# Row-tiled folds, an earlier first norm, column-paired expert matmuls, padded spreads and more filler matmuls in a four-layer attention and mixture kernel

### What does this kernel compute?

```python
# L0_xattn, the perceiver
lat = layer_norm(latents, ln_l_g, ln_l_b); x = layer_norm(x, ln_m_g, ln_m_b)   # x here: ctx; latents: the normed residual
q = lat @ Wq; k, v = split(concatenate([x, lat], axis=1) @ Wkv)                # 16 heads of 64
out = softmax(q @ k.T * scale) @ v @ Wout
# L0_ffn, the expert choice: each of 8 experts takes the 16 best of a batch's 64 tokens
probs = softmax(einsum('bsd,ed->bse', x, choice_w)); G, I = top_k(swapaxes(probs, -1, -2), k)
x_mlp = einsum('bekf,efd->bekd', silu(einsum('bekd,edf->bekf', x_in, w1)), w2)
out = zeros_like(x).at[b_idx, I].add(G[..., None] * x_mlp)
# L1_xattn, 16 heads of 8
attn = softmax(logits + neg) * group_prob; out = attn @ v @ wo_k + wo_b
# L1_ffn, the mixture: the best 2 of 16 experts of 64, and a shared one of 128
y = silu(xf @ wg) * (xf @ wu) @ wd; acc + y * c[:, None]; routed + shared
# the whole
x = x + _L0_xattn_ref(ctx_1024, _layernorm(x), ...)
x = x + _L0_ffn_ref(_layernorm(x), ...)
x = x + _L1_xattn_ref(_layernorm(x), ctx_1024, ctx_1024, group_prob, mask, ...)
x = x + _L1_ffn_ref(_layernorm(x), ...)
```

### Which lines change?

The folds are done head by head on 64 of the 128 rows, so that two heads lie in the two row halves of the array, and their zero padding is no longer loaded. The variance constants of the first norm are written by VectorE instead of being read from a loaded tile, and GpSimd applies half of that norm. ScalarE loads its table with an activation at its beginning. The selection matrix of the mixture and its weights are padded from 32 to 128 rows. The first expert-choice matmuls are each split in two column halves of 64. There are 65 filler matmuls behind the first 9 instead of 31. The start is cut into steps of the lists, and the lists of all four engines are new; the diff shows TensorE's.

```diff
+    G.parts = [G.sb(f"mx{half}_weight_parts", [P, HT, P // E1, E1]) for half in range(2)]
...
-    G.place("sel", [2 * E1, E1 * F1], F32, 1, stack)
+    G.place("sel", [P, E1 * F1], F32, 1, stack)
...
-    def tensor_start(self, pe):
+    def tensor_start(self, pe, k):
         G, bank = self.G, self.G.bank
-        pe.wait_ge(self.s_zero, 1)
-        for _ in range(WARM):
-            pe.matmul(bank[6][:], G.zero[:, 0:P], G.zero[:], start=True, stop=True)
-
-        def fold(r):
-            G.wait(pe, "wqk", r)
-            for k in range(2):
-                pair = 2 * r + k
-                mm = pe.matmul(bank[r][:, k * 256:(k + 1) * 256], G["wqk"][:, pair, 0, :],
-                               G["wqk"][:, pair, 1:3].rearrange("p e d -> p (e d)"), start=True, stop=True)
-            mm.then_inc(self.s_fold, 1)
-
-        fold(0)
-        fold(1)
-        self.transpose_kv(pe, 0)
-        fold(2)
-        fold(3)
-        for item in self.items[:4]:
-            self.tensor_item(pe, item)
+        if k == 0:
+            pe.wait_ge(self.s_zero, 1)
+            for _ in range(WARM):
+                pe.matmul(bank[6][:], G.zero[:, 0:P], G.zero[:], start=True, stop=True)
+        if k in (1, 2, 9, 10):
+            self.fold(pe, k - 1 if k < 3 else k - 7)
+        if k in (3, 4):
+            self.transpose_kv(pe, k - 3)
+        if 5 <= k < 9:
+            self.tensor_item(pe, self.items[k - 5])
+
+    def fold(self, pe, r):
+        G = self.G
+        pe.wait_ge(G.loaded["wqk"][r], 32)
+        if r >= 2:
+            pe.wait_ge(self.s_al, 2 * r - 2)
+        for k in range(2):
+            for e in range(2):
+                rows = slice(e * DH0, (e + 1) * DH0)
+                mm = pe.matmul(G.bank[2 * (r % 2) + e][:, k * D:(k + 1) * D], G["wqk"][rows, 2 * r + k, 0, :],
+                               G["wqk"][rows, 2 * r + k, 1 + e, :], start=True, stop=True)
+        mm.then_inc(self.s_fold, 1)
 
     def transpose_kv(self, pe, half):
         G = self.G
-        pe.wait_ge(self.s_ln, (12, 24)[half])
         if half == 0:
             G.wait(pe, "cols")
+        else:
+            pe.wait_ge(self.s_kvc, 2)
         for k in range(HB):
+            if k < 2:
+                pe.wait_ge(self.s_ln, (9, 19)[half] + k)
+            else:
+                pe.wait_ge(self.s_lnp, 2 * half + k - 1)
             mm = pe.transpose(G.bank[4][:, k * P:(k + 1) * P], G["kv"][:, half * HB + k, :], G["ident"])
...
+    def scalar_start(self, act, k):
         G = self.G
...
+        if k == 0:
+            act.wait_ge(self.s_half, 1)
+            act.activation(self.table[:], G.mhalf[:, 0:1], ACT.Exp)
+        if 1 <= k < 5 or 13 <= k < 17:
+            r = k - 1 if k < 5 else k - 9
+            act.wait_ge(self.s_fold, r // 2 + 1)
+            act.activation(self.heads(self.Ah, r), self.folded(r), ACT.Copy, scale=self.SCALE).then_inc(self.s_ah, 1)
...
-    def vector_start(self, dve):
+    def vector_start(self, dve, k):
         G = self.G
-        dve.memset(G.zero[:], 0.0).then_inc(self.s_zero, 1)
-
-        self.stats(dve, 0)
-        self.apply(dve, 0)
-        self.fold_low(dve, 0)
-        self.kv_copy(dve, 0, 1)
-        self.kv_copy(dve, 0, 0)
-        self.kv_low(dve, 0, 1)
-        self.fold_low(dve, 1)
-        self.kv_low(dve, 0, 0)
-        self.vector_item(dve, self.items[1])
-        self.vector_item(dve, self.items[3])
-        self.stats(dve, 1)
+        if k == 0:
+            dve.memset(G.zero[:], 0.0).then_inc(self.s_zero, 1)
+            for kind, (mul, add) in enumerate(((1.0, EPS), (1 + EPS, EPS * EPS))):
+                rows = slice(kind * S, (kind + 1) * S)
+                dve.memset(self.var[rows, 0:1], mul).then_inc(self.s_var, 1)
+                dve.memset(self.var[rows, 1:2], add).then_inc(self.s_var, 1)
+        if k in (1, 2):
+            self.stats(dve, k - 1)
+        if k in (3, 4):
+            self.apply(dve, k - 3)
+        if 5 <= k < 9 or 19 <= k < 23:
+            self.fold_low(dve, k - 5 if k < 9 else k - 15)
+        if 9 <= k < 13:
+            self.kv_copy(dve, (k - 9) // 2, 1 - (k - 9) % 2)
+        if 13 <= k < 17:
+            self.kv_low(dve, (k - 13) // 2, 1 - (k - 13) % 2)
+        if k in (17, 18):
+            self.vector_item(dve, self.items[2 * (k - 17) + 1])
 
...
+    @staticmethod
+    def heads(x, r):
+
+        return x[:, 4 * (r // 2):4 * (r // 2) + 4, :].rearrange("p (k e) d -> p k e d", e=2)[:, :, r % 2, :]
+
+    def folded(self, r):
+
+        return self.G.bank[r % 4][:, 0:2 * D].rearrange("p (k d) -> p k d", k=2)
 
...
     def apply(self, dve, half):
         kv = self.G["kv"]
         dve.wait_ge(self.s_rs, 2 * half + 2)
-        for b in range(half * HB, (half + 1) * HB):
+        for b in range(half * HB, half * HB + 2):
             dve.tensor_scalar(kv[:, b, :], kv[:, b, :], self.mv[:, b, 0:1], self.rstd[:, b:b + 1], ALU.subtract,
                               ALU.mult).then_inc(self.s_ln, 1)
 
...
-    def gpsimd_start(self, pool):
+    def gpsimd_start(self, pool, k):
         G = self.G
-        pool.memset(G.mhalf[:], -0.5).then_inc(self.s_half, 1)
-        pool.memset(G.ones[:], 1.0).then_inc(G.s_ones, 1)
-        G.wait(pool, "cols")
-        pool.wait_ge(self.s_half, 1)
-        pool.wait_ge(G.s_ones, 1)
-
-        def power(half):
+        if k == 0:
+            pool.memset(G.mhalf[:], -0.5).then_inc(self.s_half, 1)
+            pool.memset(G.ones[:], 1.0).then_inc(G.s_ones, 1)
+        if k in (1, 2):
+            half = k - 1
             part = slice(half * HB, (half + 1) * HB)
-            pool.wait_ge(self.s_ln, (8, 20)[half])
-
-            pool.tensor_scalar(self.ve[:, part], self.mv[:, part, 1], G.col("var_mul"), G.col("var_add"), ALU.mult,
+            if half == 0:
+                pool.wait_ge(self.s_var, 4)
+                pool.wait_ge(self.s_half, 1)
+                pool.wait_ge(G.s_ones, 1)
+            pool.wait_ge(self.s_ln, (8, 18)[half])
+            pool.tensor_scalar(self.ve[:, part], self.mv[:, part, 1], self.var[:, 0:1], self.var[:, 1:2], ALU.mult,
                                ALU.add).then_inc(self.s_rs, 1)
             pool.wait_ge(self.s_rs, 2 * half + 1)
             pool.tensor_tensor(self.rstd[:, part], self.ve[:, part], G.mhalf[:, part], ALU.pow).then_inc(self.s_rs, 1)
-
-        def wv_low(g):
-            cols = slice(g * 512, (g + 1) * 512)
-            pool.wait_ge(self.s_wvh, g + 1)
+        if k in (3, 4):
+            half = k - 3
+            pool.wait_ge(self.s_rs, 2 * half + 2)
+            for b in range(half * HB + 2, (half + 1) * HB):
+                pool.tensor_scalar(G["kv"][:, b, :], G["kv"][:, b, :], self.mv[:, b, 0:1], self.rstd[:, b:b + 1],
+                                   ALU.subtract, ALU.mult).then_inc(self.s_lnp, 1)
...
-    BANK = 6
-
-    def __init__(self, G):
-        self.G = G
+    def __init__(self, G, bank):
+        self.G, self.bank = G, G.bank[bank]
 
     def tensor(self, pe, count):
 
         zero = self.G.zero
         for _ in range(count):
-            pe.matmul(self.G.bank[self.BANK][:], zero[:, 0:P], zero[:], start=True, stop=True)
+            pe.matmul(self.bank[:], zero[:, 0:P], zero[:], start=True, stop=True)
...
             for e in range(4 * r, 4 * r + 4):
                 for f in range(2):
                     at = ((e % 4) * 2 + f) * HT * SLOTS
-                    mm = pe.matmul(bank[(6, 3)[r]][:, at:at + HT * SLOTS], G["w1"][:, e, f * P:(f + 1) * P],
-                                   self.xg[:, e].rearrange("p t k -> p (t k)"), start=True, stop=True)
+                    for c in range(2):
+                        rows = slice(c * S, (c + 1) * S)
+                        mm = pe.matmul(bank[(6, 3)[r]][rows, at:at + HT * SLOTS],
+                                       G["w1"][:, e, f * P + c * S:f * P + (c + 1) * S],
+                                       self.xg[:, e].rearrange("p t k -> p (t k)"), start=True, stop=True)
...
-            self.G.wait(act, "sel")
+            act.wait_ge(self.G.loaded["sel"][0], 16 * P // (2 * E1))
             act.activation(self.sel[:], self.G["sel"][:], ACT.Copy).then_inc(self.s_sel, 1)
...
-        self.parts = sb("weight_parts", [P, HT, 2, E1])
-        self.cwT = sb("weightT", [2 * E1, HT * P], FR)
+        self.parts = G.parts[half]
+        self.cwT = sb("weightT", [P, HT * P], FR)
...
+            pe.wait_ge(self.s_blank, 1)
             pe.wait_ge(*self.s_lo.at(1))
             for t in range(HT):
-                mm = pe.transpose(small[0:2 * E1, t * P:(t + 1) * P], self.parts[:, t].rearrange("p k e -> p (k e)"), ident)
+                mm = pe.transpose(small[:, t * P:(t + 1) * P], self.parts[:, t].rearrange("p k e -> p (k e)"), ident)
...
-            act.activation(self.cwT[:], small[0:2 * E1, 0:HT * P], ACT.Copy).then_inc(self.s_ctc.sem, 1)
+            act.activation(self.cwT[:], small[:, 0:HT * P], ACT.Copy).then_inc(self.s_ctc.sem, 1)
...
-        pass
+        if k == 0:
```

(112 more changed lines are left out.)

19 lines of the change are left out of this document (9 added, 10 removed), and 52 rows, old and new, of the table ORDER.

### What does the profiler show before the change?

One profiled execution on the slowest core, in us unless ns is written; L12 is line 12 of the kernel. 1 busy time (PEld: TensorE's weight loads), 2 busy tenths in 40 slices (PEclk: granted clock), 3 DMA queues, 4 the chain that ended last, 5 costly groups with the idle time before them and its releaser, 6 DMA issues.

```text
span 172.5 us, 4467 instructions; the slowest of 8 cores (169.2 to 172.5 us)
## 1 busy us (share of the span) xinstructions
PE 156.3 (91%) x1358; PEld 125.7 (73%) x1358; DVE 99.4 (58%) x300; ACT 95.6 (55%) x336; POOL 47.1 (27%) x67
## 2 busy tenths in 40 slices
PE   5579799999999999999997699999899898999993
PEld 2268679999898989879896344697476466879882
DVE  1244699554783468773124458744717876666572
ACT  0056346839738642847761356876189996137400
POOL 0020442444343853213244302309720100200000
PEclk9956999999999999999999999999999999999999
DMA  5899970000000000000000292000000000000001
GB/s 110 193 338 343 348 264 0 2 4 0 4 0 0 6 4 0 4 0 4 0 4 0 63 311 74 0 0 4 0 0 6 2 0 0 4 2 0 0 4 61
DMA packets 3670, 9.30 MB, mean 54 GB/s; under 512 B 672, under 2 KB 1312, under 8 KB 3392
## 3 DMA queue, kind: packets, MB, share of 16 engines
q1 hardware_dynamic: 3648, 9.02, 16.9%
HBM read 8.76 MB, written 0.26 MB: 52 GB/s over the span
## 4 chain that ended last, share of the span: by engine, by line
PE 72%; DVE 11%; issue 7%; DMA 4%; POOL 2%; ACT 1%; SPq 1%; DVEq 1%; POOLq 0%; ACTq 0%
PE bank L1290 8%; PE bank L377 7%; PE bank L316 6%; PE bank L327 6%; PE bank L1359 5%; PE bank L406 5%; PE bank L841 4%; DMA wqk<-in_wqk 4%; PE bank L393 4%; PE bank L340 3%; PE bank L421 3%; PE bank L1406 2%; PE bank L860 2%; PE bank L1146 2%; PE bank L1042 2%
## 5 line engine op out<-in xcount | busy, mean ns | idle before, releaser
L625 POOL TENSOR_TENSOR pc_probs<-pc_exp,pc_exp_rsum 128x512 f32<-128x512 f32 x16 | 16.6, 1040 | 36.7 <-DVE pc_exp_rsum L567 36.7
L464 ACT ACTIVATE pc_exp<-bank,pc_neg_max 128x128 f32<-128x128 f32 x64 | 22.6, 374 | 4.5 <-DVE pc_neg_max L560 4.4
L377 PE MATMUL bank<-pc_kvT,pc_q 128*128 128x128 f32 x128 | 17.3, 280 | 1.2 <-DVE pc_q L498 1.2
L1068 ACT ACTIVATE at_exp<-bank,at_neg_max 128x64 f32<-128x64 f32 x64 | 16.5, 347 | 1.8 <-DVE at_neg_max L1080 1.4
L377 PEld LDWEIGHTS bank<-pc_kvT,pc_q 128*128 128x128 f32 x128 | 15.7, 191 | 2.3 <-issue 1.8
L560 DVE TENSOR_REDUCE pc_neg_max<-bank 128x4 f32<-128x512 f32 x16 | 11.0, 687 | 9.6 <-PE bank L377 9.1
L479 ACT ACTIVATE pc_probsT<-bank 128x512 f32<-128x512 f32 x16 | 9.6, 601 | 7.9 <-PE bank L393 7.9
L464 ACT ACTIVATION_READ_ACCUMULATOR pc_exp<-bank,pc_neg_max 128x1 f32 x64 | 13.7, 214 | 0.0
L498 DVE COPY pc_v<-bank 128x512 f32<-128x512 f32 x16 | 10.9, 680 | 4.8 <-PE bank L327 4.8
L1300 ACT ACTIVATE mg_silu<-bank 128x256 f32<-128x256 f32 x18 | 6.7, 379 | 11.1 <-PE bank L1290 8.4
L406 PE MATMUL bank<-pc_probsT,pc_v 128*64 128x64 f32 x256 | 10.9, 227 | 0.3 <-issue 0.2
(11 more groups left out here) (181 smaller groups left out, 398.7 us busy)
## 6 DMA issues: line engine op xcount, KB each, us to landing
w<-in_w SPq DMA_DIRECT2D x2, 1024.0 KB, 12.4
wqk<-in_wqk SPq DMA_DIRECT2D x4, 384.0 KB, 7.2
wg<-in_wg SPq DMA_DIRECT2D x1, 576.0 KB, 6.0
wu<-in_wu SPq DMA_DIRECT2D x1, 576.0 KB, 7.7
wd<-in_wd SPq DMA_DIRECT2D x1, 576.0 KB, 9.4
kv<-in_kv SPq DMA_DIRECT2D x2, 256.0 KB, 6.0
wv<-in_wv SPq DMA_DIRECT2D x1, 512.0 KB, 9.3
wout<-in_wout SPq DMA_DIRECT2D x1, 512.0 KB, 9.9
```

Source lines behind the costliest of these rows:

```text
L377: mm = pe.matmul(bank[c % 2][:, k * P:(k + 1) * P], self.q[:, b, h:h + 2, :], self.kvT[:, b, :], start=True, stop=True)
L464: e = act.activation(self.ex[i][:, k, :], bank[i][:, k * P:(k + 1) * P], ACT.Exp, bias=self.nmax[i][:, k:k + 1], scale=-1.0, accum_out=sel ...
L625: pool.tensor_tensor(self.pn[n % 2][:], self.ex[n % 2][:], self.rz[n % 2][:].unsqueeze(2).to_broadcast((P, 4, P)), ALU.mult).then_inc(self ...
L1068: e = act.activation(self.ex[i][:, j, :], bank[i][:, j * S:(j + 1) * S], ACT.Exp, bias=self.nmax[i][:, j:j + 1], scale=-1.0, accum_out=Non ...
```

### How fast was the old version?

| what | us |
|---|---|
| time before, median of 3 runs (173.67 to 173.86) | 173.81 |
| the profiled execution's own time | 174.01 |
| its span, slowest core (the cores have 169.2 to 172.5) | 172.5 |
| TensorE matmul busy in it | 156.3 (91%) |
| VectorE / ScalarE / GpSimd busy | 99.4 / 95.6 / 47.1 |
| mean granted TensorE clock, by core | 0.98 to 1.00 |

### What was predicted before the run?

TensorE was taken to bound the kernel, its matmuls busy for 156.3 of 172.5 us; 173.8 - 3.7 (start) - 1.7 (expert choice) - 0.6 (lists) = 167.8 us, between 164.5 and 171.5.

### Did it help?

Run time went down by 3.2%.

The changed kernel takes 167.94 us (median of 4 runs, 167.79 to 169.35) against 173.84 us for the kernel before beside it: a ratio of 0.9681, 95% interval 0.9629 to 0.9733, so 5.9 us less. The profiled execution took 167.79 us; the spans of its cores are 165.0 to 166.3 us, where they were 169.2 to 172.5 us. One run of the four at 169.35 us makes the interval wide.

What follows compares the result with a forecast made beforehand.

Steps and rivals of the forecast that it cites:

- The start: Kernel's beginning, through the folds and first norm: shorter folds and no wait for the constants, booked at 3.7 us.
- eight fold pairs: Folds in the start: as row pairs of 128 columns they need 1.8 us, where eight folds occupy about 6.5 us.
- The filler ahead of them should keep the clock up: Start, ahead of the folds: filler matmuls should keep up the granted clock, down to 0.55 to 0.6 before.
- The expert choice: First expert matmuls, both halves: 79 ns saved 32 times, 2.5 us, part falling into VectorE waits; booked at 1.7 us.
- The lists: TensorE's some 7 us of idle time between 80 and 155 us: new orders may close a little, 0.6 us.
- The padded spreads: Spread matmuls padded in rows: they keep their columns and should cost TensorE nothing.
- The rival: TensorE's fixed list: misplaced fillers push real work back by 7.5 us, giving 178.6 us; chance of slower 0.09.

### Why the forecast of 167.8 us held, and which of its terms were off

The main cause of the 5.9 us is twofold. The first expert matmuls run two at a time on column halves, and this is nearly all of the 3.3 us gained behind the start. And every core now gets through the start at full clock, without waiting for the constants and with less to load (this last from one run that put two things back together), which gives the slowest core 3.0 us. With the expert matmuls put back whole the kernel took 170.6 us, and its stretch behind the start grew from 146.6 to 149.6 us; put into the kernel before alone, the pairs made it 2.3 to 2.5 us faster.

- The start, booked at 3.7 us, measured 3.0 us on the slowest core. Its largest part was explained by the wrong length. The forecast let eight fold pairs take 1.8 us instead of 6.5, but a piece of two pairs takes 0.65 us, 2.6 us in all, and 6.5 us was the length at half clock and with waits: the fastest core of the kernel before did its last four folds in 1.73 us. With the folds on all rows and their padding loaded again a piece took 0.89 us and the kernel 169.3 us. The first score matmul came 1.0 to 1.7 us later, but on the slowest core only 0.2 us of it lay from the transposes on, where the folds are, and 1.5 us in the load of kv ahead of the first norm.
- What else the start gained is the wait for the constants and the clock. With the wait put back alone the kernel took 171.4 us (ratio 0.981 against 0.968), and its first score matmul came at 17.7 to 18.1 us on the four cores that kept their clock and at 19.8 to 21.5 us on the four that lost it. With the 11 fillers of the start taken out the first score matmul of the slowest core came at 18.4 us instead of 16.9. These shares overlap and don't add up to the 3.0 us. The core of the kernel before that had least of these troubles reached the first score matmul at 16.7 us already; the changed kernel has it at 15.7 to 16.9 us.
- "The filler ahead of them should keep the clock up": right. Without the 11 fillers of the start the granted clock was 0.50 from 12 to 16 us on core 1, and 24 query matmuls took 5.24 us instead of 3.01.
- The expert choice, booked at 1.7 us from 79 ns a pair, is the term that was most undersized: 3.0 us. A pair takes 117 ns (16 in 1.87 us) against 232 ns for one whole matmul, not 153. The 153 came from a run of four pairs that follow whole-width matmuls and take 0.61 us; the same four take 0.47 us, 117 ns a pair, right behind other pairs. The 0.14 us between the two is paid once at the change of shape, and had been counted into each pair. The Trainium skill, "TensorEngine Tiling (Array Packing)", says under Key Properties that a change of tiling mode drains the engine: the 0.14 us agree. Under Theoretical Speedup the same page of the Trainium skill gives up to 2 times where a dimension is at most 64: 3.71 against 1.87 us agree. The pairs pay again at their end: a whole-width step behind them takes 0.59 us instead of 0.44. And the 232 ns of a whole matmul hold such a change as well: a run of eight behind other whole-width steps took 1.73 us, 216 ns each. The first half's 16 took 3.71 us whole and 1.87 us as pairs, the second half's, in two parts, 1.97 and 1.73 against 1.15 and 1.08 us, together 3.3 us. The forecast let a third of its 2.5 us fall into waits for VectorE; of the 3.3 us, 3.0 counted.
- The lists, booked at 0.6 us, were of about the right size, though never tried without the fillers that came with them. With whole matmuls lists and fillers together are worth 0.2 to 0.3 us behind the start on five cores (0.6 at best, and a loss on two), with the pairs 1.0 us and, on three of eight cores, the 1.1 us of a clock that fell to 0.66 under the old list.
- The padded spreads show no cost, as forecast: their 16 matmuls have a mean of 348 ns on 32 rows and 348 ns on 128, and the clock of the mixture was 1.00 before as after. They weren't tried by themselves.
- The rival, fillers that push real work back, to 178.6 us: it did not come about. The forecast treated them as padding in gaps. They are more: without the 54 behind the start the kernel took 172.2 us, with the clock at 0.50 from 95 to 105 us on its slowest core, so they hold back 3.4 us by the ratios to 4.3 us by the times. What the 34 additional ones bring beside the 31 of before is not shown.

The sum came out at 167.8 against 167.94 us because two misses cancelled, the start 0.7 us too large and the expert matmuls 1.3 us too small. That the total came so close is luck; the two places where the time fell were forecast rightly, and their sizes weren't. The slowest core's span shrank by 6.2 us and the time by 5.9.

### What carries over to other kernels?

Price a tiled matmul from a long run of its own shape, and take the change of shape as a cost by itself, once at each end of the run (0.14 and 0.15 us here). On eight cores read the start on the slowest and on the fastest core: where they differ by 3 us, the term to cut is what differs, a late transfer or a fallen clock, and not the longest group. Where TensorE waits in a stretch, its granted clock belongs in the sum: matmuls made shorter can leave it at half clock for a while and lose part of what they brought, as the pairs put into the kernel before did (1.1 of 2.3 us, on three cores). Padding that costs TensorE next to nothing can still cost at the start, by what it adds to the transfers there.

### What did the runs show of the hardware that was not expected?

- Short waits were enough to lose the clock. With the fillers of the start taken out the longest wait of TensorE behind the first 9 was 1.32 us on core 1, and its clock was 0.75 from 8 to 12 and 0.50 from 12 to 16 us. The Trainium skill, "TensorE: Matmul & The Clock Gate", says in Part 1 that the throttled state is the default and activity lifts it; the run with the 54 later fillers taken out agrees, with 2.66 of 5 us busy and then 0.50.
- Fillers on zeros hold the clock: the stretch 90 to 95 us has 4.80 us busy with them and 2.66 without, and with them its clock and the next stretch's stayed at 1.00.
- Two row halves bring less than two column halves here: 0.65 against 0.89 us for four matmuls of 128 columns (1.4 times), in runs of only four, against 2.0 times for 32 column halves in a row. The whole-width filler behind the row halves takes 0.32 us instead of 0.22, so with it the gain is 0.97 against 1.11 us.
- The recorded clock can miss a slow core: with a record of 1.00, a piece of folds took 1.22 us on two cores without the fillers of the start, against 0.65 us with them and 1.23 us on core 1, whose record shows the fall. The length of a known step, read beside the clock, tells.
